# PV by the chunk in two banks, buffers by tile parity, and centred feed-forward weights in a gated attention block

## The diff under test

PV is issued for each chunk, two steps behind its transpose, in 128-column products, into a bank for each batch of the tile; the transposed block is kept in three single-chunk buffers. There are three score banks in place of four. q, k, values and the context's unnormalised copy have a buffer for each parity of the tile. ScalarE squares the mean from PSUM, VectorE subtracts it from PSUM, and GpSimd does the relu. The values are copied once per tile, and made a tile ahead. The feed-forward takes x without normalisation: the average over the inputs is taken out of the weights by a product with a constant matrix, and the row's inverse deviation is applied with the gate at the end. All loops are unrolled.

```diff
-            def weigh(t, b, i):
-                if i == 0:
-                    pe.wait_ge(turned_kept, CHUNKS * t + JC * b + JC)
...
-                mm = pe.matmul(sums_bank(t, b)[:, :], values[:, i, b, :, :].rearrange("p a c -> p (a c)"),
-                               probs_t[b][:, i, :], start=(i == 0), stop=(i == JC - 1))
+            def weigh(g):
+                t, c = divmod(g, CHUNKS)
+                b, j = divmod(c, JC)
+                pe.wait_ge(turned_kept, g + 1)
+                if j == 0:
+                    pe.wait_ge(s_squared, t + 1)
+                    if t > 0:
+                        pe.wait_ge(var_done, 2 * (t - 1) + b + 1)
...
+                for i in range(JC):
+                    last = pe.matmul(pv_bank[b][:, P * j:P * j + P],
+                                     values[t % 2][:, i, b, :, :].rearrange("p a c -> p (a c)"),
+                                     probs_t[g % PROBS_T][:, P * i:P * i + P], start=(i == 0), stop=(i == JC - 1))
+            def average_weights(g):
+                pe.wait_ge(w_deq_done, g + 1)
+                mm = pe.matmul(side_bank[:, :], averages[:, :], w_deq[:, g, :], start=(g == 0), stop=(g == GROUPS - 1))
...
+                    g = CHUNKS * t + c
+                    if g + AHEAD_S < LAST:
+                        scores(g + AHEAD_S)
+                    turn(g)
+                    if c == (1 if t == 0 else 0) and t + 1 < TILES:
+                        project(t + 1, 1)
+                    if c == 3 and t + 1 < TILES:
+                        value_product(t + 1)
+                    if c == 6 and t + 2 < TILES:
+                        pe.wait_ge(s_kept, t + 2)
+                        project(t + 2, 0)
+                    if t == TILES - 2 and c >= 5:
+                        for group in ((0, 1), (2,), (3,))[c - 5]:
+                            average_weights(group)
+                    if g >= BEHIND_V:
+                        weigh(g - BEHIND_V)
+            turn_x(0)
+            weigh(LAST - 2)
+            weigh(LAST - 1)
+            turn_x(1)
...
-                act.copy(half_of(MEAN, t, b), sums_bank(t, b)[0:C, :]).then_inc(sums_kept, 1)
-                act.copy(half_of(VAR, t, b), sums_bank(t, b)[C:P, :]).then_inc(sums_kept, 1)
+                act.copy(MEAN[t % 2][rows_of(b), :], pv_bank[b][0:C, :]).then_inc(mean_kept, 1)
+                act.activation(mean_sq[b][C:P, :], pv_bank[b][0:C, :], ACT.Square).then_inc(mean_squared, 1)
...
+            def weights_hi(g):                       # on ScalarE; VectorE before
+                act.copy(w_hi[:, g, :], w_deq[:, g, :]).then_inc(ffn_hi_done, 1)
-            def normalise_y(u):
-                act.activation(y[u % 2][:, :], tile_of(X, u), ACT.Identity, bias=shift2[:, u:u + 1],
-                               scale=rstd2[:, u:u + 1]).then_inc(y_done, 1)
...
-                dve.tensor_tensor(mean_sq[:, :], tile_of(MEAN, t), tile_of(MEAN, t),
-                                  ALU.mult).then_inc(mean_squared, 1)
-                dve.tensor_tensor(tile_of(VAR, t), tile_of(VAR, t), mean_sq[:, :],
-                                  ALU.subtract).then_inc(var_done, 1)
-                dve.tensor_scalar(tile_of(VAR, t), tile_of(VAR, t), 0.0, None, ALU.max).then_inc(relu_done, 1)
+                dve.tensor_tensor(VAR[rows_of(b), t, :], pv_bank[b][C:P, :], mean_sq[b][C:P, :],
+                                  ALU.subtract).then_inc(var_done, 1)
+                dve.tensor_tensor(w_deq[:, g, :], w_deq[:, g, :], side_bank[:, :], ALU.subtract).then_inc(w_centred, 1)
...
+                pool.tensor_scalar(VAR[:, t, :], VAR[:, t, :], FLT_MAX, 0.0, ALU.min, ALU.max).then_inc(relu_done, 1)
```

More of the change, by code:

```diff
@@ L39, in gated_attention_ffn @@
     STACK = 6 * DMA
[L40 removed]
+    assert 2 * C == P and N == 512 and GROUPS == 4 and TILES == 8
     x_tiles = x.rearrange("(t b) c n -> t (b c) n", b=2)
@@ L48, in sb, with pair_of @@
             return ctx.enter_context(nc.sbuf_tensor(name, shape, dt))
+        def pair_of(name, shape, dt=F32):
+            return [sb(f"{name}{i}", shape, dt) for i in range(2)]
         def bank(name):
@@ L92, in gated_attention_ffn @@
         rden = sb("rden", [P, CHUNKS])
-        probs_t = [sb(f"probs_t{b}", [P, JC, N]) for b in range(2)]
-        values = sb("values", [P, JC, 2, 2, C])
-        mean_sq = sb("mean_sq", [P, N])
+        probs_t = [sb(f"probs_t{i}", [P, N]) for i in range(PROBS_T)]
+        values = pair_of("values", [P, JC, 2, 2, C])
+        MEAN = pair_of("MEAN", [P, N])
+        mean_sq = pair_of("mean_sq", [P, N])
         ident = sb("ident", [P, P])
+        averages = sb("averages", [P, P])
         power = sb("power", [P, 2])
         tanh_g = sb("tanh_g", [P, 2])
-        w_int = sb("w_int", [P, GROUPS, N], I32)
-        sz = sb("sz", [P, GROUPS, 2, N])
-        w_deq = [sb(f"w_deq{i}", [P, N]) for i in range(2)]
+        w_int = pair_of("w_int", [P, N], I32)
+        sz = pair_of("sz", [P, 2, N])
+        w_deq = sb("w_deq", [P, GROUPS, N])
         w_hi = sb("w_hi", [P, GROUPS, N], F32R)
@@ L182, in gated_attention_ffn, with rows_of, projection_bank, values_bank @@
         rstd2_done = sem("rstd2_done")
[L183 to L187, removed]
+        scale2_done = sem("scale2_done")
+        xt_turned = sem("xt_turned")
+        xt_hi_done = sem("xt_hi_done")
+        xt_lo_done = sem("xt_lo_done")
         ffn_done = sem("ffn_done")
         result_done = sem("result_done")
[L191 to L235, removed]
+        def rows_of(b):
+            return slice(C * b, C * b + C)
+        def projection_bank(t, which):
+            return pv_bank[0] if (t, which) == (0, 1) else side_bank
+        def values_bank(t):
+            return pv_bank[1] if t == 0 else side_bank
         block = ctx.enter_context(nc.Block())
@@ L301, in _ @@
                     load_weights(t - 1)
[L303 to L310, removed]
+            for u in range(TILES):
+                sp.wait_ge(result_done, u + 1)
+                sp.dma_start(out_tiles[u], result[u % 2][:, :]).then_inc(stored[u % 2], DMA)
             for i in range(2):
@@ L320, in project @@
                     (x_hi, x_lo, x_hi_done, x_lo_done, q_done), (c_hi, c_lo, c_hi_done, c_lo_done, k_done))[which]
-                into = bank_of(t, which)
+                into = projection_bank(t, which)
                 pe.wait_ge(hi_done, t + 1)
@@ L372, in value_product, with turn_x @@
                                      start=True, stop=True)
                 last.then_inc(s_done, 1)
+            def average_weights(g):
+                if g == 0:
+                    pe.wait_ge(s_kept, TILES)
+                pe.wait_ge(w_deq_done, g + 1)
+                mm = pe.matmul(side_bank[:, :], averages[:, :], w_deq[:, g, :], start=(g == 0), stop=(g == GROUPS - 1))
+                if g == GROUPS - 1:
+                    mm.then_inc(w_averaged, 1)
+            def turn_x(u):
+                pe.wait_ge(x2_done, u + 1)
+                if u == 0:
+                    pe.wait_ge(w_centred, GROUPS)
+                elif u == 1:
+                    pe.wait_ge(exp_done, LAST)
+                else:
+                    pe.wait_ge(xt_lo_done, u - 1)
+                for g in range(GROUPS):
+                    last = pe.transpose(xt_bank[u % 2][:, P * g:P * g + P], X[:, u, P * g:P * g + P], ident[:, :])
+                last.then_inc(xt_turned, 1)
@@ new lines, in feed_forward_hi @@
+            def feed_forward_hi(u):
+                pe.wait_ge(xt_hi_done, u + 1)
+                if u >= 2:
+                    pe.wait_ge(result_done, u - 1)
+                else:
+                    pe.wait_ge(exp_done, LAST)
+                    pe.wait_ge(ffn_hi_done, GROUPS)
+                    pe.wait_ge(ffn_lo_done, GROUPS)
+                for g in range(GROUPS):
+                    hi = xt_hi[u % 2][:, P * g:P * g + P]
+                    pe.matmul(ffn_bank[u % 2][:, :], hi, w_hi[:, g, :], start=(g == 0), stop=False)
+                    pe.matmul(ffn_bank[u % 2][:, :], hi, w_lo[:, g, :], start=False, stop=False)
@@ L375, in _, with feed_forward_lo @@
+            def feed_forward_lo(u):
+                pe.wait_ge(xt_lo_done, u + 1)
+                for g in range(GROUPS):
+                    mm = pe.matmul(ffn_bank[u % 2][:, :], xt_lo[u % 2][:, P * g:P * g + P], w_hi[:, g, :],
+                                   start=False, stop=(g == GROUPS - 1))
+                mm.then_inc(ffn_done, 1)
             pe.wait_ge(w_split, 1)
@@ L463, in _ @@
+            for u in range(TILES):
+                feed_forward_hi(u)
+                if u + 2 < TILES:
+                    if u == TILES - 3:
+                        feed_forward_lo(u)
+                        turn_x(u + 2)
+                        continue
+                    turn_x(u + 2)
+                feed_forward_lo(u)
         @block.scalar
@@ new lines, in _ @@
+            act.copy(k_same[0][0:C, :], k_hi[0][0:C, :].bitcast(F32)).then_inc(stacked[0], DMA)
```

(140 more changed lines are left out.)

730 lines of the change are left out of this document (265 added, 465 removed).

## The computation

```python
def attention(q, k, c, s, Wq, bq, Wk, bk, Ws, bs_):
    qp = einsum('oc,bcn->bon', Wq, instance_norm(q)) + bq[None, :, None]
    kp = einsum('oc,bcm->bom', Wk, instance_norm(k)) + bk[None, :, None]
    sp = einsum('oc,bcm->bom', Ws, s) + bs_[None, :, None]
    attn = softmax(einsum('bcn,bcm->bnm', qp, kp), axis=-1)
    mean = einsum('bnm,bvm->bvn', attn, sp)
    mean_sq = einsum('bnm,bvm->bvn', attn, sp * sp)
    std = sqrt(relu(mean_sq - mean * mean))
    return instance_norm(c) * std + mean

def ffn(x, weight_q, scales, zeros):          # weight_q in 0..15, groups of 128 inputs
    w = (weight_q - 8.0) * scales + zeros     # 512 x 512
    return x @ w.T

x = x + tanh(g_xattn) * attention(layernorm(x), context, context, context, ...)
x = x + tanh(g_ffn) * ffn(layernorm(x), ...)
```

## Baseline

| | |
|---|---|
| median of 3 runs | 202.14 us |
| the profiled execution | 201.61 us, span 199.8 us |
| PE busy | 169.4 us (85%) |
| DVE busy | 159.3 us (80%) |
| ACT busy | 128.3 us (64%) |
| POOL busy | 121.0 us (61%) |
| chain that ended last | PE 46%, DVE 32%, issue 10%, ACT 7% |

### One profiled run, no edit

One profiled execution on the slowest core, in us unless ns is written; L12 is line 12 of the kernel. 1 busy time (PEld: TensorE's weight loads), 2 busy tenths in 40 slices (PEclk: granted clock), 3 DMA queues, 4 the chain that ended last, 5 costly groups with the idle time before them and its releaser, 6 DMA issues.

```text
span 199.8 us, 3232 instructions
## 1 busy us (share of the span) xinstructions
PE 169.4 (85%) x752; PEld 114.1 (57%) x752; DVE 159.3 (80%) x338; ACT 128.3 (64%) x272; POOL 121.0 (61%) x143
## 2 busy tenths in 40 slices
PE   0449889999799979988996998799969893999993
PEld 0327656665566557646744674566537442887881
DVE  3979787689878977996899689965977787999751
ACT  2437678875768595868676777677594984653510
POOL 2237397368537854873577267695899957598200
PEclk9999999999999999999999999999999999799999
DMA  6058683649556945674385535064400000011322
GB/s 218 38 123 244 151 208 122 156 110 257 147 117 153 257 133 130 158 274 105 105 204 216 133 96 139 0 158 102 111 0 0 3 0 0 3 52 52 127 83 105
DMA packets 13273, 23.93 MB, mean 120 GB/s; under 512 B 2128, under 2 KB 2256, under 8 KB 13264
## 3 DMA queue, kind: packets, MB, share of 16 engines
q1 hardware_dynamic: 13264, 23.83, 44.1%
HBM read 9.67 MB, written 2.10 MB: 59 GB/s over the span
## 4 chain that ended last, share of the span: by engine, by line
PE 46%; DVE 32%; issue 10%; ACT 7%; POOL 2%; DMA 1%; DVEq 1%; ACTq 0%
PE pv_bank L359 15%; PE turn_bank L346 7%; PE score_bank L336 5%; PE score_bank L337 5%; DVE VAR L693 4%; PE proj_bank L371 3%; DVE neg_max L669 3%; DVE X L713 3%; DVE X L680 3%; DVE CTX L650 2%; PE proj_bank L324 2%; PE score_bank L436 2%; PE score_bank L440 2%; PE score_bank L437 2%; DVE q_lo L663 2%
## 5 line engine op out<-in xcount | busy, mean ns | idle before, releaser
L887 POOL TENSOR_SCALAR probs<-probs,rden 128x512 f32<-128x512 f32 x64 | 56.3, 880 | 34.2 <-DVE rden L675 34.0
L483 ACT ACTIVATE probs<-score_bank,neg_max 128x512 f32<-128x512 f32 x64 | 44.2, 691 | 33.4 <-DVE neg_max L669 33.1
L359 PE MATMUL pv_bank<-probs_t,values 128*128 128x512 f32 x120 | 59.6, 599 | 1.7 <-ACT VAR L500 1.7
L669 DVE TENSOR_REDUCE neg_max<-score_bank 128x1 f32<-128x512 f32 x64 | 43.8, 685 | 18.6 <-PE score_bank L337 17.9
L346 PEld LDWEIGHTS turn_bank<-ident,probs 128*128 128x128 f32 x256 | 31.8, 142 | 19.3 <-issue 7.2
L346 PE MATMUL turn_bank<-ident,probs 128*128 128x128 f32 x256 | 39.0, 276 | 2.7 <-ACT probs_t L491 2.7
L336 PE MATMUL score_bank<-k_same,q_stack 128*128 128x512 f32 x64 | 37.5, 586 | 2.8 <-DVE k_cross L760 2.5
L491 ACT COPY probs_t<-turn_bank 128x512 f32<-128x512 f32 x64 | 37.1, 583 | 0.2
L359 PEld LDWEIGHTS pv_bank<-probs_t,values 128*128 128x128 f32 x120 | 20.3, 190 | 11.7 <-issue 8.4
L337 PE MATMUL score_bank<-k_cross,q_stack 128*128 128x512 f32 x64 | 26.3, 411 | 0.0
L336 PEld LDWEIGHTS score_bank<-k_same,q_stack 128*128 128x128 f32 x64 | 12.8, 200 | 9.4 <-issue 4.8
(11 more groups left out here) (100 smaller groups left out, 288.3 us busy)
## 6 DMA issues: line engine op xcount, KB each, us to landing
X<-in_x SPq DMA_DIRECT2D x8, 256.0 KB, 2.8
CTX<-in_context SPq DMA_DIRECT2D x8, 256.0 KB, 3.2
q_stack<-q_hi SPq DMA_DIRECT2D x16, 128.0 KB, 2.2
q_stack<-q_lo SPq DMA_DIRECT2D x16, 128.0 KB, 2.3
ctx_now<-in_context SPq DMA_DIRECT2D x8, 256.0 KB, 2.6
sz<-in_scales_zeros SPq DMA_DIRECT2D x4, 512.0 KB, 5.0
out<-result SPq DMA_DIRECT2D x8, 256.0 KB, 2.0
k_same<-k_hi SPq DMA_DIRECT2D x15, 128.0 KB, 2.3
```

Of the source, the lines that this page charges most:

```text
L359: mm = pe.matmul(sums_bank(t, b)[:, :], values[:, i, b, :, :].rearrange("p a c -> p (a c)"), probs_t[b][:, i, :], start=(i == 0), stop=(i ...
L483: act.activation(probs[c % SBANKS][:, :], score_bank[c % SBANKS][:, :], ACT.Exp, bias=neg_max[:, c:c + 1], accum_out=den[:, c:c + 1]).then ...
L669: dve.tensor_reduce(neg_max[:, c:c + 1], score_bank[c % SBANKS][:, :], AX_X, ALU.max, negate=True).then_inc(max_done, 1)
L887: pool.tensor_scalar(probs[c % SBANKS][:, :], probs[c % SBANKS][:, :], rden[:, c:c + 1], 1.0, ALU.mult, ALU.mult).then_inc(probs_done, 1)
```

## Expected

The prediction took TensorE as the attention loop's fullest engine, though not back to back, and the feed-forward as the tail's limit. Its terms: 202.1 - 5 + 2 - 4.5 = 194.6 us, range 190.0 to 199.5.

## Timing with the edit

Faster: a run takes 6.0% less time than it did.

The kernel takes 190.01 us (median of 4 runs, 189.28 to 190.94) against 202.21 us for the kernel before in the same comparison: a ratio of 0.9399 (95% interval 0.9357 to 0.9441), 12.2 us faster. The prediction said 194.6 us (190.0 to 199.5) and faster with 0.87: the direction was right, and the measured time lies 0.01 us inside the lower end of the range.

The account below looks back on a forecast made before the run.

Parts of the forecast that it names:

- TensorE is the fullest engine, but not back to back; 1.8 us of a tile is waiting and stretched issue: Attention loop: a tile takes 18.2 us, TensorE's own work 16.4 us, so 1.8 us is waiting and stretched issue.
- TensorE's waiting falls to about 0.8 us; net 0.8 us a tile, -5 us: Attention loop: waiting falls from 1.8 to about 0.8 us, net 0.8 us a tile, about -5 us over 6.5 tiles.
- PV by the chunk costs 0.24 us a tile: Attention loop, PV: eight 128-column instructions take 0.89 in place of 0.86 us, plus 0.24 us a tile.
- Projections of q and k fall in different steps: Attention loop: the projections of q and k fall in different steps and need no single shared buffer; no separate size given.
- Averages and casts: +2 us: Tiles 6 and 7: weight averages add 3.4 us on TensorE, ScalarE gets four casts; some falls into slack, +2 us.
- The gap before the feed-forward closes, the slow start shrinks: -4.5 us: Tail: the 4.5 us gap between last PV and feed-forward mostly closes and its slow start shrinks, -4.5 us.
- with VectorE close behind: Tail: once the gap closes, the 8 x 3.2 us of feed-forward limit, with VectorE close behind.
- Three score banks and GpSimd's extra work might cost 0.15 us a chunk: 205 us: Strongest way to slower: each of 64 chunks waits 0.15 us more, with weight averages about 205 us; chance of slower 0.10.

## Review

### Why the prediction was right in direction and short in size

**The main cause.** In the attention the kernel before let TensorE, its fullest engine, wait. In five steady tiles, 95.15 us, it stood idle 9.5 us: 5.8 us for q's low part, which VectorE made behind the squared mean, the variance and the relu; 2.9 us for x's low part, which GpSimd makes; 0.8 us for ScalarE's copy out of the one PV bank. After the change TensorE waits for nothing in these tiles, a tile takes 16.84 us in place of 18.84 (the last two before: 19.3), and the five give 11.1 of the 11.5 us that the span lost. With the variance's work alone put back on VectorE in its old steps, the tile is 18.65 us long and the ratio to the kernel before is 0.9968 in place of 0.9399; with the same instructions put back in other steps, the tile is 17.31 us and the ratio 0.9577, at the same VectorE busy time (15.4 us). So it is mostly the placement of VectorE's work, not its amount. Some 0.2 us of the 1.81 us that it cost to put the variance back in the old steps seem to come from something else that the change brought: it scales a group of weights on VectorE just ahead of q's low part in four of the five tiles. In the one interval without that, the variance put back costs 1.6 us.

With PV by the batch in the changed kernel the tile is 17.74 us and the ratio 0.9654. PV by the chunk is thus needed for the whole gain, but that run also had to move a variance and the addition of the mean to later steps of VectorE, and most of the waiting in it is again for q's low part (0.6 us of 0.9 a tile); how much is the grain of PV by itself isn't shown. The parts can't be added up: put back one at a time they cost 1.81 and 0.90 us a tile, more together than the 2.00 us that the whole change gives. In the old structure, with its loops unrolled (a tile of 19.10 us), VectorE without the square and the relu gave 0.90 us a tile when nothing was loaded onto ScalarE, and 0.43 us when the square went to ScalarE, behind the single PV bank. The loops themselves were no cost: unrolled, the kernel before takes 0.5% longer.

**"TensorE is the fullest engine, but not back to back; 1.8 us of a tile is waiting and stretched issue."** The mechanism was right, the size was not. The tile was taken as 18.2 us, from the first and the last start of the line that keeps the keys, divided by six intervals. One interval is 14.20 us long; the steady tile is 18.84 us. Against the 16.4 us of own work the gap was 2.4 us: 1.7 us in which TensorE stood idle, and 0.7 us by which its busy time (17.13 us) is longer than that sum.

**"TensorE's waiting falls to about 0.8 us; net 0.8 us a tile, -5 us."** This is the step that failed in size, and the largest miss. The own work by the prediction's sum is 16.6 us a tile after the change, and the tile takes 16.84 us, so 0.2 us was left, not 0.8. The stretch of five tiles gave -11.1 us. The prediction gave no reason for 0.8 us to stay, and all three waits of the kernel before are gone. The one for GpSimd's low part of x stayed away when the variance, PV by the batch, or q's old step was put back, and in the unrolled kernel before it fell from 2.0 to 0.5 us in three tiles when VectorE's square was left out; what else removed it isn't shown.

**"PV by the chunk costs 0.24 us a tile."** Right: eight 128-column instructions take 0.89 us against 0.86 us, in the changed kernel too. That with it a tile's sums are ready earlier, so that VectorE's work on them can stand earlier, was not said; with PV by the batch and that work later the tile is 0.90 us longer.

**"Projections of q and k fall in different steps"**, named as a cause of less waiting. Wrong: with q's projection back in its old step the ratio is 0.9378 and the tile 16.83 us. The separate buffers for q and k, named beside it, and the single copy of the values were put back in no run.

**"Averages and casts: +2 us", and the start, which was not in the sum.** From the start to the keys of tile 2 the changed kernel is 2.3 us later, and from the keys of tile 7 to the last PV 0.5 us longer. Taken one by one these mislead. By the keys of tile 2 the changed kernel has done PV of two more chunks and one more value product, 2.7 us of work that the kernel before did at the end of the attention. TensorE's idle time up to there is 11.7 us before and 11.8 us after, so nothing was lost at the start; the work was only moved there. Together the two stretches are 2.8 us longer, 0.8 us more than the term. TensorE's busy time in them grew by 3.8 us, of which the eight averaging instructions are 1.72 + 0.86 + 0.86 = 3.44 us in the chain, as estimated, and its idle time shrank by 1.0 us. The prediction granted 1.4 us for that slack. The chain of the changed kernel goes over ScalarE's casts in the last tile. No run isolates averages or casts.

**"The gap before the feed-forward closes, the slow start shrinks: -4.5 us."** The gap went from 4.52 to 0.57 us. The start of the feed-forward was slow before because products came every 0.43 us (169.98, 170.41, 170.84 us) where the loop's came every 0.23; the granted clock was 0.51 from 170 to 172.5 us and 1.00 behind it, so this stretch ran almost wholly on the lower of the two levels (1.2 against 2.4 GHz), after TensorE had been idle 2.40 and 0.79 us shortly before. (The 0.77 us that the prediction set against the loop's 0.23 is how long one product is in the timeline; in that view the loop's products are about 0.4 us long. The paces to compare are 0.43 and 0.23 us.) The Trainium skill ("TensorE: Matmul & The Clock Gate", section "What's actually happening") says that the clock has just these two levels, and that activity raises it; the trace agrees. In the changed kernel the granted clock is 1.00 at the start of the feed-forward, and the products come every 0.23 us. But the stretch behind it grew by 0.8 us all the same. TensorE now waits there for VectorE's residual sums, 2.0 us behind the first product:

```profile
PE score_bank L353 <- DVE X L670: 1.3, 2, 1.2
PE side_bank L353 <- DVE X L670: 0.8, 2, 0.6
```

That the feed-forward would limit "with VectorE close behind" was thus right, and the term came out at -4.0 + 0.8 = -3.2 us.

**"Three score banks and GpSimd's extra work might cost 0.15 us a chunk: 205 us."** Didn't happen: TensorE waits for no bank and for no probabilities in the steady tiles.

The sum of the misses: -6.1 us in the steady tiles, +0.8 in the first and last tiles together and +1.3 in the tail make -4.0 us, from -7.5 forecast to the -11.5 us of the spans. That the range held all the same, by 0.01 us, is luck: the steady tiles alone missed by more than the distance from 194.6 to its lower end, and the other two misses went the other way.

Open is what a change of steps alone would give in the kernel before: moving the variance was tried in the changed kernel only. Open too is the 1.8 us by which the unrolled kernel before is above its own work with its square left out (18.20 against 16.4 us a tile); 0.9 us of that is idle time of TensorE and 0.9 us longer busy time.

### What to carry to other kernels

Where the fullest engine isn't back to back, look for the one wait per period and follow the chain behind it: what counts is the work that stands between the last free moment of the other engine and the operand that is waited for, not that engine's total, and moving it a few steps can be worth most of what removing it is (here 1.34 of 1.81 us a tile). Offloading to a third engine pays less if that engine holds a buffer that the first one needs: behind one PV bank it was worth 0.43 us a tile, where leaving the work out gave 0.90. Read a period from neighbouring starts in the steady state, not from the first and last divided by their number. And before reading a stretch between two marks as gain or loss, count what work each kernel has done by the mark.

### What the runs showed of the hardware that was not expected

The subtraction of the squared mean, from SBUF before and from PSUM after (durations min/median/max in ns):

```profile
L693 DVE TENSOR_TENSOR VAR<-VAR,mean_sq x7: 1061/1672/1674, 47.3 to 159.3; 128x512 f32 x5, 128x512 f32<-128x512 f32 x2
```

```profile
L637 DVE TENSOR_TENSOR VAR<-pv_bank,mean_sq x16: 692/694/695, 36.9 to 160.4; 64x512 f32<-64x512 f32 x16
```

From two SBUF tiles it took 1.06 to 1.67 us, and in the kernel with the variance put back between 0.67 and 1.67 us for the same shape. At 85.03 us of the kernel before, where it took 1.67 us, it stood beside an operation of GpSimd of 1.27 us that began at 84.88; where it took 0.67 us, at 142.85 us of the kernel with the variance put back, GpSimd was idle until 143.04. With one operand in PSUM all sixteen took 0.69 us, also where GpSimd began an operation of 1.29 us beside it (70.28 us, beside 70.26). So two halves from PSUM cost VectorE 1.39 us, less than the one whole from SBUF cost in the steady tiles before (1.67), but more than that took with the variance put back (0.86). The Trainium skill ("SBUF — State Buffer", section "SBUF: two separate sides") says that VectorE and GpSimd share a pair of ports as an exclusive lock, which an operation of VectorE with two SBUF inputs needs against an operation of GpSimd that reads SBUF, and one with at most one SBUF input, outside the two-port modes, doesn't; by that rule, the trace agrees.

Plain float32 products of 128 columns with new weights each ran every 0.11 us (eight in 0.89 us, against 0.86 us for two of 512 columns), and in the steady tiles, with the weight loads busy 15.35 of 16.84 us, TensorE never stood idle.

The profile's row of the granted clock reads 1.00 in the first 18 us of both kernels, though products of 512 columns come there every 0.43 us, the pace of the stretch at 0.51, and every 0.23 us behind it. So at the start of a kernel the pace of the products says more than that row.
